# A two-layer transformer block on one core: each engine's order of phases from a written table in place of a list schedule

**Profile.** The page is one execution under the profiler, slowest core; times in us unless marked ns, Lnnn a source line. Parts: engine busy times, 40 slices in busy tenths (PEclk is TensorE's granted clock), DMA queues, the critical chain, the costliest instruction groups (busy, mean ns, idle before and its releaser), DMA issues. The chain is left out here.

```text
span 1689.6 us, 28968 instructions
## 1 busy us (share of the span) xinstructions
PE 1563.7 (93%) x10883; PEld 915.6 (54%) x10898; DVE 1237.3 (73%) x3042; ACT 812.6 (48%) x1544; POOL 147.3 (9%) x162
## 2 busy tenths in 40 slices
PE   6699899999999999999999999999999999898988
PEld 3164565455654475554754556445665446555556
DVE  6959757996578866797668965789567984754844
ACT  4144445545464454645455353644545454363645
POOL 1110110101101020000201001010200201000000
PEclk9899999999999999999999999999999999898999
DMA  9140450024400252020700225002530034205000
GB/s 324 46 151 8 146 168 2 17 75 148 117 3 16 75 192 73 3 82 19 245 10 2 90 98 167 2 16 75 188 77 4 23 116 145 60 2 151 3 15 13
DMA packets 50280, 133.88 MB, mean 79 GB/s; under 512 B 6272, under 2 KB 22592, under 8 KB 45536
## 3 DMA queue, kind: packets, MB, share of 16 engines
q1 hardware_dynamic: 50144, 132.03, 23.9%
HBM read 80.86 MB, written 46.04 MB: 75 GB/s over the span
## 5 line engine op out<-in xcount | busy, mean ns | idle before, releaser
L1457 DVE TENSOR_TENSOR arena_AB<-qT,kT 128x2048 f32<-128x2048 f32 (+3 forms) x240 | 399.5, 1714 | 11.5 <-ACT kT L1174 7.6
L1506 DVE CUSTOM_DVE_ANT_0 bank<-bank,causal_b 128x512 f32<-128x512 f32 (+3 forms) x512 | 233.7, 523 | 100.1 <-PE bank L1837 99.6
L1765 PE MATMUL bank<-arena_AB,slot_w 128*32 128x512 f32 x1408 | 196.7, 615 | 38.2 <-DVE arena_AB L1457 38.0
L1238 ACT ACTIVATE arena_AB<-bank 128x512 f32<-128x512 f32 (+1 forms) x352 | 169.2, 585 | 97.9 <-PE bank L1853 97.3
L1275 ACT ACTIVATE arena_F<-bank,kept 128x512 f32<-128x512 f32 (+1 forms) x256 | 155.0, 680 | 17.8 <-PE bank L1682 16.0
L1098 POOL TENSOR_TENSOR rstd_F<-var_eps_F,minus_half 128x4 f32<-128x4 f32 (+1 forms) x34 | 49.0, 1442 | 926.7 <-DVE var_eps_F L1383 926.7
L1682 PE MATMUL bank<-cont_hi,by_cont 128*128 128x512 f32 (+3 forms) x289 | 119.6, 418 | 10.5 <-DVE arena_AB L1506 6.7
L1963 PE MATMUL bank<-kept,arena_F 128*128 128x256 f32 x512 | 120.9, 382 | 2.2 <-ACT arena_F L1292 1.5
L1682 PE MATMUL bank<-xnT,kept 128*128 128x512 f32 x256 | 118.2, 612 | 1.8 <-ACT ident_b L1312 0.9
L1682 PE MATMUL bank<-arena_F,kept 128*128 128x512 f32 (+1 forms) x272 | 118.2, 576 | 0.4 <-DVE arena_F L1608 0.3
L1950 PE MATMUL bank<-arena_F,kept 128*64 128x512 f32 (+1 forms) x512 | 115.5, 587 | 0.8 <-ACT arena_F L1275 0.3
(11 more groups left out here) (218 smaller groups left out, 2580.1 us busy)
## 6 DMA issues: line engine op xcount, KB each, us to landing
arena_AB<-band SPq DMA_DIRECT2D x32, 1344.0 KB, 6.7
arena_AB<-stacks SPq DMA_DIRECT2D x64, 384.0 KB
stacks<-arena_AB SPq DMA_DIRECT2D x48, 256.0 KB, 2.7
band<-arena_AB SPq DMA_DIRECT2D x32, 328.0 KB, 3.2
stacks<-xnT SPq DMA_DIRECT2D x32, 256.0 KB, 2.5
band<-kT SPq DMA_DIRECT2D x4, 1352.0 KB, 21.3
stacks<-xn SPq DMA_DIRECT2D x16, 256.0 KB, 2.9
kept<-kept_pack SPq DMA_DIRECT2D x1, 2869.0 KB, 18.7
```

The source lines that it names most:

```text
L1238: nc.scalar.activation(p_T[:, n % RS, cols[0]:cols[-1] + 1, 0:w], ps[:, 0:len(cols) * w].rearrange("p (c q) -> p c q", c=len(cols)), ACT.E ...
L1457: ins = nc.vector.tensor_tensor(prod[SET_AT[i]][:, col:col + c, :], qT[:, hf, :].unsqueeze(1).broadcast_to([P, c, T]), k, ALU.mult)
L1506: ins = nc.vector.tensor_tensor_reduce(out=s, in0=s, in1=causal[:, (TT - 1 - i) * P:T], scale=-1.0, scalar=BIG, op0=ALU.add, op1=ALU.min, ...
L1765: ins = nc.tensor.matmul(ps[HS * col:HS * (col + 1), :], slot_w[:, slot(n), :], prod[SET_AT[i]][:, col, :], start=r == 0, stop=False, skip ...
```

**Starting point.**

| | before |
|---|---|
| time, median of 3 | 1698.63 us |
| the profiled execution's time | 1691.89 us |
| its span | 1689.6 us |
| mean granted TensorE clock | 0.983 of full speed |
| TensorE (PE) busy | 1563.7 us, 93% |
| VectorE (DVE) busy | 1237.3 us, 73% |
| ScalarE (ACT) busy | 812.6 us, 48% |
| GpSimd (POOL) busy | 147.3 us, 9% |
| moved by DMA | 133.88 MB |

**Computes.**

```python
x = x + attn_a(layernorm(x), w_qkv, w_out, pos_bias, scale_embed, if_gain)
x = x + ffn(layernorm(x), ...)
x = x + attn_b(layernorm(x), Wq, bq, Wk, bk, Wv, bv, Wo, bo)
x = x + ffn(layernorm(x), ...)             # x: (8, 512, 256) f32, 16 heads of 16

def attn_a(x, ...):                        # local: 44 offsets back (0..40, 128, 96, 384)
    q, k, v = split(x @ w_qkv)
    idx = arange(T)[:, None] - offsets[None, :]
    scores = einsum('bhtd,bhtjd->bhtj', q, k[idx] * (1 + scale_embed)) / 4 + pos_bias
    attn = softmax(where(idx >= 0, scores, lowest))
    return (einsum('bhtj,bhtjd->bhtd', attn, v[idx]) * if_gain) @ w_out

def attn_b(x, ...):                        # causal attention over 512 positions
    attn = softmax(where(causal, Q @ K.T / 4, -inf))
    return (attn @ V) @ Wo + bo

def ffn(x, ...):                           # 8 experts, the best 2 of each row, width 64 -> 256 -> 64
    cont = sigmoid(x @ enc_W + enc_b) @ s2c_W + s2c_b
    probs = softmax(tanh(cont @ rW1 + rb1) @ rW2 + rb2)
    gates = top_2_normalised(probs)
    out = sum(gates[e] * (relu(cont @ We1[e] + be1[e]) @ We2[e] + be2[e]) for e in range(8))
    return layernorm(sigmoid(sigmoid(out @ c2s_W + c2s_b) @ dec_W + dec_b)) * ln_g + ln_b
```

**Patch.** The list schedule with its offsets is taken out. A table holds, for each engine, the whole order of its phases: `B4.3x2` means the next two blocks of line 3 of the fifth call of stage B (a line is one of the chains of phases that a call is made of, and keeps its own order). The order within a line is as before, and so are the phases, their instructions and the buffers. A pass over the table with modelled durations still hands out the PSUM banks; some of the modelled durations are changed, and no instruction is. DMA queues other than the order in which SyncE issues are untouched. The table has one string per engine (DVE, POOL, PE, ACT, SP); pieces of two of them are shown, and four of the changed durations.

```diff
-    p.put("pow", ("POOL", 1.0, ("stats", "DVE")))
+    p.put("pow", ("POOL", 1.3, ("stats", "DVE")))
...
-        p.put(("pr", i), ("PE", 0.78 if far else 0.89, ("oNT", i, "ACT")), ("DVE", 0.36))
+        p.put(("pr", i), ("PE", 0.87 if far else 0.98, ("oNT", i, "ACT")), ("DVE", 0.36))
...
-        p.put(("S", h, n), ("PE", (0.2, 0.25, 0.1)[n], ("stack", h // 4, "DMA")), ("DVE", (0.64, 0.76, 0.38)[n]))
+        p.put(("S", h, n), ("PE", (0.216, 0.219, 0.109)[n], ("stack", h // 4, "DMA")), ("DVE", (0.64, 0.76, 0.38)[n]))
...
-        p.put(("enc", m), ("PE", us(1.29, 0.05), *[("turn", k, "DVE") for k in range(KD)]), ("ACT", us(0.6, 0.16)))
+        p.put(("enc", m), ("PE", us(1.4, 0.04), *[("turn", k, "DVE") for k in range(KD)]), ("ACT", us(0.6, 0.16)))
...
-LOAD, CLOCK = 0.1, 1.0
-TICK, DEPTH = 0.02, 0.53
-
-PULL = {
-    ("A", "ACT"): {"turn": -887, "qk": -12893, "v": 725, "sT": -10228, "p": 1769, "pA": -932, "oT": -3176, "oNT":
...
-CALL_PULL = {
-    "A": [-22630, 2596, -489, -4582, 0, 2893, 4842, -247],
-    "setup": [2057],
-    "B": [0, 54, 418, -1136, 970, 3745, 0, 16793],
...
+LOAD = 0.1
+ORDERS = {
+    "DVE":
+        "A0.0x2 S0.0 A0.1x24 A1.0 A0.2x2 A1.0 A0.6 A0.2 A0.6 A0.2 S0.0x2 A0.4x2 A0.7x2 A0.9 A0.4x2 A0.6 A0.4x2 A0.6 "
...
+    "PE":
+        "A0.0x5 S0.0 A0.0 A0.1x7 A0.0 A0.1x2 S0.0 A0.1x5 S0.0 A0.1x3 A0.0 A0.1x7 A0.2x4 A1.0x5 A0.4x11 A0.7 S0.0 A0.4 "
...
+        "B7.4x2 B7.3x4 B7.4 B7.3x5 B7.4 B7.3 B7.4 B7.3x2 B7.4x2 B7.5x2 B7.6 B7.5 B7.6 B7.7 B7.5 B7.7 B7.6x2 B7.7x2 "
+        "G0.0x6 H0.0x2 G0.0 H0.0x4 G0.1x3 G0.0 H0.0 G0.0 G0.1x5 H0.0 H0.1x5 H0.0 G0.4 H0.1 G0.3 H0.1x2 G0.1x2 G0.3x2 "
+        "G0.4 H0.4 H0.3 G0.3 H0.1x2 G0.1 H0.1 H0.3x2 H0.1 H0.4 G0.1x2 H0.1 H0.3 G0.1 H0.1 H0.3 H0.1x2 G0.1 G0.3 G0.1 "
+        "H0.4 G0.4 H0.4 G0.4 H0.0x2 G0.0x4 H0.0x2 G0.0 H0.0x2 G0.0",
...
-    followers = {x: [] for x in blocks}
-    for x, needs in waiting.items():
-        for y in needs:
-            followers[y].append(x)
-    for of in queues.values():
-        for line in of.values():
-            for x, y in zip(line, line[1:]):
-                followers[x].append(y)
-    rank = {}
...
-    def urgency(x):
-
-        u, name, engine = x
-        kind = name[0] if isinstance(name, tuple) else name
-        return PULL.get((u.stage, engine), {}).get(kind, 0) + CALL_PULL[u.stage][u.nth] - DEPTH * rank[x]
-
-    first = {x: urgency(x) for x in blocks}
-    done, free, order, fills = {}, {e: 0.0 for e in queues}, {e: [] for e in queues}, {}
+
+    order, lanes = {}, {}
+    for e, text in ORDERS.items():
+        lanes[e] = []
+        at = {line: 0 for line in queues[e]}
+        for token in text.split():
+            line, _, number = token.partition("x")
+            call, _, which = line.partition(".")
+            u = CALL_OF[call]
+            for _ in range(int(number or 1)):
+                lanes[e].append(queues[e][u, int(which)][at[u, int(which)]])
+                at[u, int(which)] += 1
+        assert all(at[line] == len(of) for line, of in queues[e].items()), e
+        order[e] = [x[0:2] for x in lanes[e]]
+
+    done, free, head, fills = {}, {e: 0.0 for e in lanes}, {e: 0 for e in lanes}, {}
     used = [0] * BANKS
     reader_of = [(SETUP, "biases", "DVE") if n in SETUP_BANKS else None for n in range(BANKS)]
-    heads = {e: {line: 0 for line in of} for e, of in queues.items()}
-
-    def start_of(x):
-
-        u, name, engine = x
-        t = RELEASE.get((u, name), 0.0) if engine in ("DVE", "ACT") else 0.0
+
+    def ready(x):
+
+        t = RELEASE.get((x[0], x[1]), 0.0) if x[2] in ("DVE", "ACT") else 0.0
         for y in waiting[x]:
+            if y not in done and y[2] == "DMA":
+                landed = ready(y)
+                if landed is None:
+                    return None
+                done[y] = landed + blocks[y]
             if y not in done:
                 return None
             t = max(t, done[y])
-        if engine == "PE" and u is not SETUP:
-            number = len(fills_of(u.stage, name)[0])
-            if number:
-                ready = banks_ready()
-                if len(ready) < number:
-                    return None
-                t = max(t, ready[number - 1][0])
         return t
 
     def banks_ready():
 
         return sorted((0.0 if x is None else done[x], n) for n, x in enumerate(reader_of) if x is None or x in done)
 
-    left, last_tiled = len(blocks), False
-    while left:
-        best = None
-        for e, of in queues.items():
-            for which, line in of.items():
-                if heads[e][which] == len(line):
-                    continue
-                x = line[heads[e][which]]
-                t = start_of(x)
-                if t is None:
-                    continue
-                if e == "PE":
-                    t = max(t + LOAD, free[e] + (LOAD if tiled(x[0], x[1]) != last_tiled else 0.0))
-                elif e != "DMA":
-                    t = max(t, free[e])
-                key = (int(t / TICK + 0.5), first[x])
-                if best is None or key < best[0]:
-                    best = (key, t, x)
-        _, t, x = best
-        u, name, e = x
-        heads[e][line_of(u, name)] += 1
-        if e != "DMA":
-            order[e].append((u, name))
-            if e == "PE":
-                last_tiled = tiled(u, name)
-            free[e] = t + blocks[x] / (CLOCK if e == "PE" else 1.0)
-        done[x] = t + blocks[x] / (CLOCK if e == "PE" else 1.0) + AFTER[e]
-        if e == "PE" and u is not SETUP:
-            names, reader = fills_of(u.stage, name)
-            for fill, (_, n) in zip(names, banks_ready()):
-                reader_of[n] = (u, name, reader) if isinstance(reader, str) else (u, *reader)
-                fills[u, fill] = (n, used[n])
+    def advance(e):
+
+        if head[e] == len(lanes[e]):
+            return False
+        x = lanes[e][head[e]]
+        t = ready(x)
+        if t is None:
+            return False
+        if e == "PE":
+            names, reader = fills_of(x[0].stage, x[1]) if x[0] is not SETUP else ([], None)
+            banks = banks_ready()
+            if len(banks) < len(names):
+                return False
+            if names:
+                t = max(t, banks[len(names) - 1][0])
+            before = lanes[e][head[e] - 1] if head[e] else None
+            turn = tiled(x[0], x[1]) != (tiled(before[0], before[1]) if before else False)
+            t = max(t + LOAD, free[e] + (LOAD if turn else 0.0))
+            for fill, (_, n) in zip(names, banks):
+                reader_of[n] = (x[0], x[1], reader) if isinstance(reader, str) else (x[0], *reader)
+                fills[x[0], fill] = (n, used[n])
                 used[n] += 1
-        left -= 1
+        free[e] = max(t, free[e]) + blocks[x]
+        done[x] = free[e] + AFTER[e]
+        head[e] += 1
+        return True
+
+    while any(head[e] < len(lanes[e]) for e in lanes):
+        moved = False
+        for e in lanes:
+            while e != "PE" and advance(e):
+                moved = True
+        moved = advance("PE") or moved
+        assert moved, {e: lanes[e][head[e]] for e in lanes if head[e] < len(lanes[e])}
     return order, fills
 
 
+CALL_OF = {u.stage + str(u.nth): u for u in ATTENTION + EXPERT_CALLS} | {"S0": SETUP}
```

More of the change, by code:

```diff
@@ L247, in weigh @@
         g, k = STEPS[n]
-        p.put(("PV", n), ("PE", (1.0, 0.78, 0.6, 0.37)[k], *[("ST", n, m, "ACT") for m in range(len(SHARE[k]))],
+        p.put(("PV", n), ("PE", (1.0, 0.76, 0.48, 0.33)[k], *[("ST", n, m, "ACT") for m in range(len(SHARE[k]))],
                           *([("v", m, "ACT") for m in range(2)] if n == 0 else [])))
@@ L290, in expert_phases @@
     for m in range(KF):
-        p.put(("enc", m), ("PE", us(1.29, 0.05), *[("turn", k, "DVE") for k in range(KD)]), ("ACT", us(0.6, 0.16)))
+        p.put(("enc", m), ("PE", us(1.4, 0.04), *[("turn", k, "DVE") for k in range(KD)]), ("ACT", us(0.6, 0.16)))
     p.put("cont", ("PE", us(3.43, 0.05), *[("enc", m, "ACT") for m in range(KF)]), ("ACT", us(1.15, 0.3)), ("DVE", us(0.6, 0.1)))
-    p.put("rh", ("PE", us(0.46, 0.05), ("cont", "DVE")), ("ACT", us(0.6, 0.16)))
+    p.put("rh", ("PE", us(0.468, 0.004), ("cont", "DVE")), ("ACT", us(0.6, 0.16)))
     p.put("lg", ("PE", us(1.0, 0.0), ("rh", "ACT")), ("DVE", us(1.9, 0.9)))
@@ L297, in expert_phases @@
             needs = [("eo", (n - RH) // 4, "PE")] if n >= RH else []
-            p.put(("hid", n), ("PE", us(0.46, 0.05), ("cont", "DVE"), *needs), ("ACT", us(0.6, 0.16), *needs))
+            p.put(("hid", n), ("PE", us(0.468, 0.004), ("cont", "DVE"), *needs), ("ACT", us(0.6, 0.16), *needs))
             if n == 1:
@@ L311, in expert_phases @@
             needs = [("hid", 4 * n + k, "ACT") for k in range(4)]
-            p.put(("eo", n), ("PE", us(1.87, 0.15), *needs),
+            p.put(("eo", n), ("PE", us(1.79, 0.05), *needs),
                   ("DVE", us(0.67, 0.1) if n == 0 else us(1.52, 0.25), ("gb", n, "ACT")))
```

(29 more changed lines are left out.)

**Outcome.** Run time went down by 3.0%.

With the written table the kernel takes 1645.93 us, the median of four executions (1644.02 to 1650.9), against 1697.98 us before (four executions, 1695.17 to 1700.28): a ratio of 0.9699, 95% interval 0.9672 to 0.9726.

A forecast was written before the change was run, and what follows sets the result against it. TensorE, busy 1563.65 us, sets the time, so only its idle of about 126 us can be won; 15 us (middle) + 3 (tail) = 18 us of 1698.63, so about 1681 us, range 1663 to 1700.

The forecast's parts named there:

- The sign: Whole kernel: the change makes it faster by over 0.3%, chance 0.68; within 0.3%, 0.15; slower by over 0.3%, 0.17.
- That only TensorE's idle could be won, and that its own work stays: Whole span: only TensorE's idle, about 126 us, can be won, where other ready work fills it; its own work stays.
- That the middle yields 15 us: From 150 to 1350 us: the table hides half of TensorE's 30.3 us of product, score and copy waits, 15 us.
- That the tail yields 3 us: Tail: interleaving the two last half calls may hide 3 us of the 6.5 us wait for normalised expert rows.
- That the start yields nothing: Start: nothing taken from 31 us of TensorE waits, 17.7 for key products and 13.0 for first normalised rows.
- The strongest way to the other side: Strict in-order queues stand TensorE before wrong phases; product and copy waits half double, about 1711 us; slower, chance 0.17.

**Why the prediction was wrong.**

The sign was right, the size was not: 18 us were forecast and 52 came. The main cause of the outcome is the order of phases. With the table and the old durations for the bank pass the kernel took 1648.0 us, with the new durations in the old list schedule 1720.4, against 1697.98 before and 1645.93 after.

That only TensorE's idle could be won, and that its own work stays. This step failed. The matmuls did stay, but the time in which at least one of them ran did not: 17.2 of the 47.1 us by which the span fell came off TensorE's busy time. Two things add up to about that much. One is the stall itself. Matmuls that follow each other overlap (in the trace after, four of 0.61 us each take 1.94 us in a row), and at an idle gap that overlap is lost, which the profile counts as busy. With a needless wait put behind each of 68 encoder phases the kernel took 1720.2 us, and in pieces at full clock (2.4 GHz) 16 of the stalls added 12.2 us of idle time and 3.7 us of busy time, 0.23 us each (the ends of matmuls are modelled in the profile, so the sum is measured, and its division is the profile's). By the records the change took the idle gaps of TensorE, short ones counted too, from 208 to 144; 64 gaps at that price are, as an estimate, 15 us. The other is the clock. Busy time at half clock (1.2 GHz) fell from 46 to 35 us, worth at most 5 us: it fell by 7 us in the start (the first 198 us before) and by 13 in the tail (the last 450 us before), where TensorE idles long, and rose from 2.8 to 12.2 us in the middle, which hid up to 4.7 us of what the fewer stalls gave there. No run parts the two over the whole span.

The Trainium skill, "TensorE: Matmul & The Clock Gate", section "Step-by-step: what each phase is for", says that the drain of one matmul overlaps the fill of the next, and that a single isolated matmul, which can't hide its drain, costs 219 cycles above its columns. The trace agrees in kind: four matmuls of 0.61 us take 1.94 us in a row. Its section "Single matmul latency" puts what stands above the columns at about 166 ns at full clock; as an estimate from that page 16 stalls would cost 2.7 us of busy time, and the run shows 3.7, which decides.

That the middle yields 15 us, half of the 30 us of product, score and copy waits. As idle time this came close, but by luck: 12.3 us between 190 and 1213 us of the run (from the closing of the first expert call, F0, to the opening of F11). It was the mixture that was off. Product waits fell from 16.7 to 2.5 us and score waits from 4.3 us to none in the list, copy waits stayed at 5 us, and about 6 us of other idle time came in, so that the half of all was right by cancelling. The busy time that comes with it, 4.7 us, was not in the sum.

That the tail yields 3 us. This term was the one most mis-sized: from the opening of F11, at 1239 us before, to the end the span fell by 21.4 us, 12.8 of them idle; in the prediction's own tail, which begins near the opening of F12 at 1347 us, it fell by 18.6 us, 9.3 of them idle (with 21 of 2033 matmuls fewer in it). The term had been taken from a single row of waits, 6.5 us for normalised expert rows, and that row grew to 9.6. From F11 on there were 41 us of idle time, about half of it in rows of 1 to 5 us that were not counted. Nor does the tail live on what the table did earlier: with the old order up to F11 and the table only behind it, the tail took 430.9 us, against 429.0 with the table throughout and 450.4 with the old order.

That the start yields nothing, because the new table still runs 24 products of the first batch in a row. The "still" was wrong: the old order put the second batch's statistics in the middle of them, at 40 us, and the table puts them at 68. The start fell by 8.7 us, 4.8 of them idle; with the old order put back up to the decoder of the first expert call, and nowhere else, the kernel took 1652.9 us, against 1645.9.

The strongest way to the other side, strict queues that make TensorE stand before the wrong phase, left a small trace at most: waits for the band from memory rose from 2.2 to 4.3 us in the middle, and the copy waits that were to half double stayed (5.1 and 5.4 us).

**What to carry to other kernels.**

Where one engine is busy over 90% of the span, count its stalls, not only its idle time: here a short stall cost TensorE 0.76 us of idle and 0.23 us of busy time. A granted clock that is printed as 1.00 is rounded: in a stretch of 408 us it hid 3.4 us at half clock, so look for these before reading a small difference in busy time. Sum all of a stretch's idle time (length minus busy) before judging what can be won in it; the largest row of waits was 6.5 of 41 us in the tail before. And check the order that a schedule really had, from the trace, before saying that a new one leaves it as it was.

**What the runs showed that was not expected.**

TensorE's busy time is no constant of the program: 1546.5 to 1573.1 us in the traces of five orders of the same work, part of it by the clock (32 to 52 us of it at half speed). A kernel that hands nearly three quarters of its PSUM fills to other banks, in the same order, runs in the same time (1648.0 and 1645.9 us). And new modelled durations under the old offsets of a list schedule cost 1.2% (1720.4 us), though they changed no instruction, only the order and the banks.
